# One gather in fifty-six moved from GpSimd to single-row DMAs of SyncE in a graph network kernel

## The chip, the cores and the metric

The kernel runs on one core of one Trainium2 chip. The metric is the device time of one execution in microseconds, as the median of several runs. The profile is of one such execution.

## The reference

The inputs are 12500 nodes with 64 features each (`x`) and 200000 edges (`src`, `dst`), sorted by `dst`. Two blocks follow, each a residual: `x = x + block(relu(layernorm(x)))`.

The first block is two graph convolutions, the part that the change touches:

```
def gcn_conv(x, edge_index, W, b, num_nodes):
    ...
    norm = dinv[src] * dinv[dst]
    h = x @ W
    msg = h[src] * norm[:, None]
    out = jax.ops.segment_sum(msg, dst, num_segments=num_nodes)
    return out + b
h = jax.nn.relu(gcn_conv(x, edge_index, W1, b1, n))
out = jax.nn.relu(gcn_conv(h, edge_index, W2, b2, n))
```

The second block computes `relu([x[src], x[dst]] @ W1 + b1) @ W2 + b2` for every edge and takes the mean over the edges of each target node.

## The kernel before, in words

**Tiles and groups.** Edges are cut into tiles of 128 (one edge per partition) and groups of `GT` = 8 tiles. There are `G` = 196 groups, the last with three tiles. Since edges are sorted by target, one group's targets fall into a window of 128 nodes. For each group TensorE multiplies the eight tiles of gathered source rows (128 edges x 64 features) with one-hot matrices (128 edges x 128 targets) into PSUM, and VectorE adds the 128-column result into the accumulator `acc` at the group's window (`add_window`, line 757). There are three such passes over all groups: `conv1`, `conv2` and `edge`. A convolution gathers rows of 64 floats (256 bytes) from a table in device memory that the stage before has stored, the edge pass rows of 128 floats.

**Where a convolution's rows come from.** Of a full group's eight tiles, GpSimd gathers seven, tile by tile, with one indirect DMA each of 128 rows (`gather_group`, line 537). They go into one of `SLOTS` = 8 buffers, `gath[:, s]` with s = group mod 8. GpSimd may start on a group when VectorE has staged its indices (`stage`, line 760), which happens as soon as the group eight before has been added; so GpSimd can be up to eight groups ahead. The eighth tile (`COL_TILE` = 7) is fetched on chip: the table is also held transposed in SBUF (`u_cols`), and VectorE (56 of the 128) and ScalarE (72) copy one column per edge into `cols` (lines 796 and 1043). The column's address comes from a register: each engine loads 16 addresses at a time from `col_idx` (line 336). TensorE turns the finished columns into rows (line 1256) and ScalarE copies these to SBUF (`b_win`, line 1049). Columns are copied three groups ahead.

**SyncE in a convolution.** Once every four groups it waits until VectorE and ScalarE have used the older half of `col_idx` and reloads it (`load_indices`, line 437). Once every round of eight groups it also stores one chunk of a table that is computed beside the pass: in `conv1` a chunk of the second table at slot 7 (line 430), in `conv2` a chunk of the source table at slot 3 (line 466). Otherwise it is idle.

**Order.** Every engine runs its own written order over the groups: `for_groups` is a loop over rounds of eight slots, with `body(g, s)` for each group, and small pieces of later stages (`chunk`) hung in at fixed slots (line 1220 is the chunk's product on TensorE). Engines meet through semaphores alone. `added[p]` starts at 2 and counts the groups added; TensorE's wait for gathers is a list of pairs (semaphore, value) that `conv_sums` hands to `sum_group` (line 1237 holds its matrix products, all of them behind all waits). The next thing in TensorE's order behind a group's sum is `turn_columns` for the next group. ScalarE's order in a group is: copy the turned rows of the next group, then its 72 columns for the group three ahead.

**Before the first convolution** SyncE loads edges and nodes; some of these loads are of one partition, the smallest 256 bytes (line 395). In the edge pass SyncE loads two things per group with computed addresses, the window of the target table (line 481) and the group's targets (line 483).

Of the kernel before, what the change touches and what calls it, by code (L numbers as in the profile page):

```python
# [8 lines left out]
I32 = mybir.dt.int32  # L9
# [4 lines left out]
P = 128  # L14
# [5 lines left out]
GT = 8  # L20
GE = GT * P
SLOTS = 8
# [6 lines left out]
TABLE_PIECE = 5  # L29
EARLY = 8  # L30
COL_TILE = GT - 1
COL_BUFS = 4
COL_AHEAD = 3
HALF = SLOTS // 2
BY_DVE = 56
BY_COLS = P
VALUES = 16
CONVS = ("conv1", "conv2")
# [3 lines left out]
def gnn_program(nc, x, src, dst, w1, b1, w2, b2, ew1, eb1, ew2, eb2, out):  # L42
    N, D = x.shape
# [5 lines left out]
    G = -(-E // GE)  # L49
# [16 lines left out]
    assert CHUNKS % 2 == 1 and CHUNKS % TABLE_PIECE == 0 and NP >= N + W and G % DG == 0  # L66
    assert DSTEPS % 2 == 1 and 2 * DSTEPS < NB
    HALVES = -(-(G - 1) // HALF)
    assert AHEAD < N // CN and CB * H == 512 and MAIN + SLOTS < G
    assert COL_AHEAD < COL_BUFS and G % HALF == 0  # L70

    u_tab = {p: nc.dram_tensor(f"{p}_table", (NP, D), F32, kind="Internal").ap() for p in CONVS}
# [5 lines left out]
    addr_row = nc.dram_tensor("column_addresses", (G, GE), I32, kind="Internal").ap()  # L78
    extra_row = nc.dram_tensor("group_extra_windows", (G,), F32, kind="Internal").ap()

    def tiles(g):

        return LAST_TILES if isinstance(g, int) and g == G - 1 else GT

    def has_columns(p, g):

        return p in CONVS and not (isinstance(g, int) and g >= G - 1)

    def pool_tiles(p, g, s):

        return COL_TILE if has_columns(p, g) else tiles(g)

    def pool_count(p, g, s):

        each = 16 * (COL_TILE if p in CONVS else GT)
        return uses(g, s, SLOTS) * each + 16 * pool_tiles(p, g, s)

    def column_use(p, g):

# [10 lines left out]
    def uses(g, s, ring):  # L110

        return g // ring if isinstance(g, int) else (g - s % ring) // ring

    with ExitStack() as ctx:
        def sb(name, shape, dt=F32):
            return ctx.enter_context(nc.sbuf_tensor(name, shape, dt))

        def sem(name):
            return ctx.enter_context(nc.semaphore(name))
# [5 lines left out]
        gath = sb("gath", [P, SLOTS, GT, H])  # L125
# [27 lines left out]
        b_rows = hidden[:, :, 0:CB, :]  # L153
        u_cols = acc[D:2 * D, :]
        u_bytes = u_cols.bitcast(U8)
        U_BASE = nc.lookup_mloc(acc).addr + D * PARTITION_STRIDE
        cols = hidden[D:2 * D, 0, 0:COL_BUFS, :]
        col_idx = hidden[0:1, 1, :, :].bitcast(I32).rearrange("a (h s) e -> a h s e", h=2)
# [10 lines left out]
        chunk_sums = sb("chunk_sums", [P, CN])  # L169
        ordered = sb("ordered", [1, 1], I32)  # L170
        select = sb("select", [U, WU, P])
        deg_stage = sb("deg_stage", [U, 2, HG * WU])
        far_col, far_hi = sb("far_col", [P, GT]), sb("far_hi", [P, GT], BF16)
        rel_rows_b = sb("rel_rows_b", [P, RE], BF16)
# [34 lines left out]
        added = {p: sem(f"added_{p}") for p in PASSES[1:]}  # L209
        slot_ready = {p: sem(f"slot_ready_{p}") for p in PASSES[1:]}  # L210
        gathered = {p: [sem(f"gathered_{p}_{s}") for s in range(SLOTS)] for p in PASSES[1:]}
        any_turn = sem("any_turn")
        col_idx_loaded = [sem(f"col_idx_loaded_{k}") for k in range(2)]
        cols_by_dve, cols_by_act = sem("cols_by_dve"), sem("cols_by_act")
        cols_turned, col_rows_ready = sem("cols_turned"), sem("col_rows_ready")
        pass_done = sem("pass_done")
        rows_ready = {p: sem(f"rows_ready_{p}") for p in PASSES[1:]}
# [116 lines left out]
        def load_addresses(eng, row):  # L334

            _, values = nc.values_load_multi_w_load_instructions(  # L336
                row, engines=[eng.engine], min_val=U_BASE, max_val=U_BASE + 4 * (N - 1),
                skip_runtime_bounds_check_because="sources are nodes, at most N - 1")
            return [nc.s_assert_within(v - U_BASE, 0, 4 * (N - 1), skip_runtime_bounds_check_because=
                                       "sources are nodes, at most N - 1") for v in values]  # L340
# [42 lines left out]
        def _(sp):  # L383
# [48 lines left out]
            def fetch_rows(p):  # L432
                consumed = CONVS.index(p) * (G - 1)

                def load_indices(g, s):
                    half = index_half(p, s) % 2
                    sp.dma_start(col_idx[0:1, half], addr_row[bass.ds(g, HALF), COL_TILE * P:].unsqueeze(0)
                                 ).then_inc(col_idx_loaded[half], 16)

                def body(g, s):  # L440
                    if s % HALF == 0 and not (isinstance(g, int) and g + HALF >= G):
                        sp.wait_ge(cols_by_dve, g + consumed + HALF + 1)
                        sp.wait_ge(cols_by_act, g + consumed + HALF + 1)
                        sp.sem_inc(any_turn, 1)
                        load_indices(g + HALF, s + HALF)
                if consumed:
                    sp.wait_ge(cols_by_dve, consumed + HALF + 1)
                    sp.wait_ge(cols_by_act, consumed + HALF + 1)
                    sp.wait_ge(table_stored[p], 16 * STORES[p])
                load_indices(0, 0)  # L450
                return body

            sp.wait_ge(rel_stored, 48)
# [696 lines left out]
        def _(pe):  # L1150

            pe.wait_ge(consts_made, 1)
            for rows, ready, turned, banks in (
# [4 lines left out]
                for j in range(2 * GT):  # L1158
                    last = pe.transpose(banks[j // 4][:, j % 4 * R:(j % 4 + 1) * R],
                                        rows[0:R, j * P:(j + 1) * P], ident[0:R, 0:R])  # L1160
# [31 lines left out]
            for q in range(WU):  # L1192
                last = pe.matmul(ps_z[:, 0, 0:NB], select[:, q, :],
                                 deg.rearrange("l (b q) -> l q b", q=WU)[:, q, :],
                                 start=(q == 0), stop=(q == WU - 1))
# [33 lines left out]
            def sum_group(p, g, s, weights, waits):  # L1229
                k, n = s % 2, tiles(g)  # L1230
                for what, value in waits:
                    pe.wait_ge(what, value)
                pe.wait_ge(onehot_ready[p], g + 1)
                pe.wait_ge(added[p], g + 1)
                for c in range(n):
                    lhs = weights(c)
                    last = pe.matmul(ps_a[0:lhs.shape[1], k, 0:W], lhs, onehot[:, k, c, :],  # L1237
                                     start=(c == 0), stop=(c == n - 1))
                last.then_inc(summed[p], 1)
# [19 lines left out]
            def conv_sums(p, chunk=None):  # L1259
                def body(g, s):  # L1260
                    waits, rows = [(gathered[p][s], pool_count(p, g, s))], lambda c: gath[:, s, c, 0:D]
                    if has_columns(p, g):
                        k = column_buffer(p, s, COL_BUFS)
                        waits.append((col_rows_ready, column_use(p, g) + 1))
                        rows = lambda c: gath[:, s, c, 0:D] if c < COL_TILE else col_rows[:, k, :]
                    sum_group(p, g, s, rows, waits)
                    turn_columns(p, g + 1, (s + 1) % SLOTS)
                turn_columns(p, 0, 0)
                for_groups(pe, body, chunk)

                def sweep_conv(g, n, j):
                    pe.wait_ge(sw[p]["gathered"], n * (16 * GT) + 16 * GT)
                    sweep_sum(p, n, lambda c: gath[:, 0, c, 0:D])
                sweep(pe, sweep_conv)
                pe.wait_ge(pass_done, PASSES.index(p) + 1)
# [128 lines left out]
```

## Time and profile before

| | us |
|---|---|
| median of three runs | 5649.64 |
| lowest and highest run | 5644.03, 5651.69 |
| the profiled execution | 5644.12 |
| its span (first to last instruction) | 5642.3 |
| mean granted TensorE clock in it | 0.667 of full speed |

The span has three large parts: to about 170 us the setup (degrees, normalisation, first table), to about 1880 us `conv1`, to about 3607 us `conv2`, and then the edge pass. Times of the trace are microseconds from the start of the span. "Busy" is the time in which an engine executes a data instruction; register operations, branches, semaphores and the issue of DMAs by SyncE are not in it, but have rows of their own where a line of the kernel is asked for, with the sequencer's name (SPq for SyncE's). "Issue" as a releaser means that the engine waited for nothing that the profile shows. For a wait on several semaphores the releaser named is the last of them by the profile.

### The profile page before, as it was taken

What the parts mean: (1) busy time and instruction counts of PE and PEld (TensorE: products, weight loads), DVE (VectorE), ACT (ScalarE), POOL (GpSimd) and SP (SyncE); (2) the same over time, 40 slices, a digit from 0 to 9 for tenths busy, and PEclk for the clock granted to TensorE, in tenths of its full rate; (3) what the DMA queues carried; (4) which work ended last, traced back from release to release, by engine and by line L of the source; (5) the groups of instructions that cost most, each with busy time, mean ns of one, the idle gap of its engine ahead of it and who ended that gap; (6) DMA issues with size and microseconds to landing.
All of it is one profiled execution on the core that took longest, in us unless ns stands there. A gap on an engine that the chain in (4) does not pass through costs nothing.

```text
span 5642.3 us, 109792 instructions
## 1 busy us (share of the span) xinstructions
PE 2942.4 (52%) x15876; PEld 2663.3 (47%) x15877; DVE 3090.6 (55%) x25008; ACT 3299.6 (58%) x29212; POOL 4123.0 (73%) x4416
## 2 busy tenths in 40 slices
PE   4454444444444455555545555676555555555555
PEld 3344444444444344444444444565555555555555
DVE  5576666666666477776666667443333333333333
ACT  4898888888888699999988889421111111111111
POOL 2677777777777677777777777577777777777776
PEclk9656565555556665555555555577777777777787
DMA  2211111111111111111111111233333333333332
GB/s 51 45 29 30 30 30 30 31 30 30 30 30 30 27 28 31 32 32 32 32 34 32 32 32 31 68 105 85 84 85 86 85 86 86 86 86 86 86 86 75
DMA packets 275429, 292.60 MB, mean 52 GB/s; under 512 B 129044, under 2 KB 180386, under 8 KB 274358
## 3 DMA queue, kind: packets, MB, share of 16 engines
q0 software_dynamic: 137568, 192.36, 14.0%
q1 hardware_dynamic: 136012, 94.14, 5.9%
q14 instruction: 653, 5.35, 0.3%
q8 instruction: 28, 0.46, 0.0%
q10 hardware_dynamic: 1168, 0.30, 0.0%
HBM read 261.61 MB, written 24.87 MB: 51 GB/s over the span
## 4 chain that ended last, share of the span: by engine, by line
POOL 58%; issue 21%; ACT 12%; DVE 3%; PE 2%; ACTq 1%; DVEq 1%; DMA 1%; POOLq 1%; SPq 0%
POOL gath L537 58%; ACT hidden L1043 10%; ACTq L336 1%; PE ps_a L1237 1%; DVE hidden L796 1%; PE ps_z L1220 0%; DVEq L336 0%; DVEq L373 0%; PE ps_a L1172 0%; ACT b_win L1049 0%; DVE hi_hot L665 0%; DVE onehot L616 0%; PE ps_z L1210 0%; POOLq L543 0%; ACT acc L1037 0%
## 5 line engine op out<-in xcount | busy, mean ns | idle before, releaser
L537 POOL DMA_INDIRECT gath<-conv_table,idx x2736 | 2582.1, 944 | 883.0 <-issue 830.2
L1043 ACT ACTIVATE hidden<-acc 64x4 uint8 x28080 | 2762.9, 186 | 244.7 <-issue 235.0
L1237 PE MATMUL ps_a<-onehot,gath 128*64 128x128 f32 x5472 | 1243.2, 419 | 1498.8 <-DMA gath<-conv_table,idx 1076.6
L796 DVE TENSOR_REDUCE hidden<-acc 64x4 uint8 x21840 | 1589.4, 165 | 793.9 <-issue 791.8
L537 POOL DMA_INDIRECT gath<-source_table,idx x1563 | 1510.9, 967 | 509.2 <-issue 475.7
L1237 PEld LDWEIGHTS ps_a<-onehot,gath 128*64 128x64 f32 x5472 | 1098.4, 224 | 1563.9 <-issue 930.2
L1136 ACT ACTIVATE hidden<-hidden 128x1024 f32<-128x1024 f32 x196 | 206.6, 1054 | 1690.3 <-DVE hidden L913 1690.3
L1348 PE MATMUL ps_e<-b_win,onehot_t 128*128 128x128 f32 x3126 | 657.8, 396 | 813.5 <-DVE onehot_t L901 813.5
L1348 PEld LDWEIGHTS ps_e<-b_win,onehot_t 128*128 128x128 f32 x3126 | 611.3, 300 | 849.9 <-issue 470.1
L913 DVE TENSOR_TENSOR hidden<-ps_e,gath 128x1024 f32<-128x1024 f32 x196 | 239.4, 1221 | 1258.5 <-DMA gath<-source_table,idx 1243.2
L744 DVE TENSOR_TENSOR onehot<-ps_a,rel_col 128x1024 f32<-128x1024 f32 x588 | 715.2, 1216 | 123.3 <-issue 114.8
L1237 PE MATMUL ps_a<-onehot,hidden 128*128 128x128 f32 x3126 | 458.8, 310 | 1.8 <-ACT hidden L1136 1.8
L1237 PEld LDWEIGHTS ps_a<-onehot,hidden 128*128 128x128 f32 x3126 | 451.9, 230 | 2.7 <-ACT hidden L1136 2.7
L757 DVE TENSOR_TENSOR acc<-ps_a,acc 64x128 f32 (+1 forms) x588 | 163.6, 278 | 189.6 <-PE ps_a L1237 188.6
L1237 PE MATMUL ps_a<-onehot,b_win 128*64 128x128 f32 x780 | 229.9, 395 | 0.0
L1237 PEld LDWEIGHTS ps_a<-onehot,b_win 128*64 128x64 f32 x780 | 165.8, 221 | 0.0
L1049 ACT ACTIVATE b_win<-ps_e 128x64 f32<-128x64 f32 x390 | 85.2, 219 | 135.0 <-issue 78.0
L901 DVE TENSOR_SCALAR onehot_t<-rel_bc,pidx 128x1024 f32<-128x1024 bf16 x196 | 149.8, 764 | 18.8 <-DMA rel_bc<-relative_targets_bf 9.8
L1256 PE MATMUL ps_e<-ident,hidden 64*128 64x64 f32 x390 | 131.8, 338 | 19.5 <-ACT hidden L1043 19.5
L1256 PEld LDWEIGHTS ps_e<-ident,hidden 64*128 64x128 f32 x390 | 65.2, 167 | 135.7 <-issue 135.7
L1220 PE MATMUL ps_z<-w_sb,chunk_sums 64*128 64x64 f32 x352 | 75.1, 380 | 81.2 <-ACT chunk_sums L1027 81.2
L760 DVE COPY idx<-src_col 128x8 int32 (+1 forms) x588 | 105.1, 182 | 13.4 <-DMA conv_table<-t_sb 12.3
(131 smaller groups left out, 1163.3 us busy)
## 6 DMA issues: line engine op xcount, KB each, us to landing
rel_bc<-relative_targets_bf SPq DMA_DIRECT2D x196, 256.0 KB
gath<-conv_table,idx POOLq DMA_INDIRECT x2736, 2.4
gath<-source_table,idx POOLq DMA_INDIRECT x1563, 2.5
b_win<-target_table SPq DMA_DIRECT2D x196, 64.0 KB
source_table<-onehot_t SPq DMA_DIRECT2D x25, 256.0 KB, 2.5
target_table<-hidden SPq DMA_DIRECT2D x25, 256.0 KB, 2.5
conv_table<-t_sb SPq DMA_DIRECT2D x5, 640.0 KB, 7.7
conv_table<-t_sb SPq DMA_DIRECT2D x25, 128.0 KB, 2.0
```

The lines of the kernel that those rows point to most:

```text
L537: pool.indirect_dma_start(out=gath[:, s, c, 0:width], out_offset=None, in_=table, in_offset=bass.IndirectOffsetOnAxis(ap=idx[:, s, c:c + 1 ...
L744: dve.tensor_tensor(onehot[:, k, 0:n, :], ps_iota[:, k, :].unsqueeze(1).to_broadcast([P, n, W]), rel_col[:, bass.ds(g * GT, n)].unsqueeze( ...
L757: dve.tensor_tensor(window, ps_a[0:rows, k, 0:W], window, ALU.add).then_inc(added[p], 1)
L760: dve.tensor_copy(idx[:, s, :], src_col[:, bass.ds(g * GT, GT)]).then_inc(slot_ready[p], 1)
L796: columns = column_steps(dve, lambda out, col: dve.tensor_reduce(out.unsqueeze(2), col.unsqueeze(2), AX_X, ALU.max), p, 0, BY_DVE, cols_by ...
L901: dve.tensor_scalar(onehot_t[:, k, :], rel_bc[:, k, :], pidx[:, 0:1], None, ALU.is_equal).then_inc(onehot_t_ready, 1)
L913: dve.tensor_tensor(hidden[:, k, 0:n, :], ps_e[:, k, 0:n * H].rearrange("p (c f) -> p c f", f=H), gath[:, s, 0:n, :], ALU.add).then_inc(me ...
L1043: columns = column_steps(act, lambda out, col: act.activation(out, col, ACT.Copy), p, BY_DVE, BY_COLS, cols_by_act)
L1136: act.activation(rows, rows, ACT.Relu).then_inc(hidden_ready, 1)
L1237: last = pe.matmul(ps_a[0:lhs.shape[1], k, 0:W], lhs, onehot[:, k, c, :], start=(c == 0), stop=(c == n - 1))
L1256: pe.transpose(ps_e[0:BY_COLS, k, 0:D], cols[:, column_buffer(p, s, COL_BUFS), 0:BY_COLS], ident[D:2 * D, D:2 * D]).then_inc(cols_turned, 1)
L1348: last = pe.matmul(ps_e[:, k, c * H:(c + 1) * H], onehot_t[:, k, c * P:(c + 1) * P], b_win[:, k, :], start=True, stop=True)
```

## The change

In each round of eight groups of both convolutions, tile 6 of the group in slot 7 (`ROW_SLOT`, `ROW_TILE`) is no longer gathered by GpSimd. SyncE fetches its 128 rows instead, each with a DMA of its own of one row (256 bytes), 16 rows beside each of the round's eight groups. The addresses are read from the list that the column copies use too. They are loaded to one partition (`row_idx`, in the space of `select`) in two halves, and from there 16 at a time into registers. SyncE waits at slot 0 until the group before has been added (the tile's last reader), and at slots 0 and 4 for the half's indices. TensorE's sum of the slot-7 group waits for both halves' rows as well. GpSimd issues six gathers for slot 7 and seven for the others, and 55 instead of 56 in a round. Rounds 0 to 23 of each pass are changed; the last four groups have no slot 7.

```diff
+ROW_SLOT, ROW_TILE = SLOTS - 1, GT - 2
...
+    ROW_TURNS = (G - 1) // SLOTS
+    assert P == SLOTS * VALUES and (G - 1) % SLOTS < ROW_SLOT
...
     def pool_tiles(p, g, s):
 
+        if p in CONVS and s == ROW_SLOT:
+            return ROW_TILE
         return COL_TILE if has_columns(p, g) else tiles(g)
...
+    def has_rows(p, g):
+
+        return p in CONVS and not (isinstance(g, int) and g // SLOTS * SLOTS + ROW_SLOT >= G - 1)
...
+        u_flat = {p: u_tab[p].rearrange("n d -> (n d)") for p in CONVS}
...
+        row_idx = select[:, :, :].rearrange("u q p -> u (q p)")[0:1, 0:P].bitcast(I32)
...
+                def load_row_indices(first, h):
+                    at = h * (P // 2)
+                    group = first + ROW_SLOT
...
+                    sp.dma_start(row_idx[:, at:at + P // 2],
+                                 addr_row[bass.ds(group, 1), ROW_TILE * P + at:ROW_TILE * P + at + P // 2]
+                                 ).then_inc(row_idx_loaded[h], 16)
+
+                def fetch_part(g, s):
+                    turn = CONVS.index(p) * ROW_TURNS + uses(g, s, SLOTS)
+                    h = s // HALF
+                    if s == 0:
+                        sp.wait_ge(added[p], g + 2)
+                        sp.sem_inc(any_turn, 1)
+                    if s % HALF == 0:
+                        sp.wait_ge(row_idx_loaded[h], turn * 16 + 16)
+                        sp.sem_inc(any_turn, 1)
+                    at = s * VALUES
+                    for j, node in enumerate(load_addresses(sp, row_idx[0:1, at:at + VALUES])):
+                        sp.dma_start(gath[at + j:at + j + 1, ROW_SLOT, ROW_TILE, 0:D],
+                                     u_flat[p][bass.ds(node * (D // 4), D)].rearrange("(a d) -> a d", a=1)
+                                     ).then_inc(rows_fetched[h], 16)
+                    if s % HALF == HALF - 1 and not (isinstance(g, int) and g // SLOTS + 1 >= ROW_TURNS):
+                        load_row_indices(g - s + SLOTS, h)
+
                 def body(g, s):
                     if s % HALF == 0 and not (isinstance(g, int) and g + HALF >= G):
...
                         load_indices(g + HALF, s + HALF)
+                    if has_rows(p, g):
+                        fetch_part(g, s)
...
                 load_indices(0, 0)
+                for h in range(2):
+                    load_row_indices(0, h)
                 return body
...
+                    if s == ROW_SLOT:
+                        turn = CONVS.index(p) * ROW_TURNS + uses(g, s, SLOTS)
+                        waits += [(half, turn * (8 * P) + 8 * P) for half in rows_fetched]
                     sum_group(p, g, s, rows, waits)
```

## Rows read from the trace of the kernel before

**Rows 1.** The page: busy time and share of the span.

```profile
PE 2942.4 (52%) x15876; PEld 2663.3 (47%) x15877; DVE 3090.6 (55%) x25008; ACT 3299.6 (58%) x29212; POOL 4123.0 (73%) x4416
```

**Rows 2.** By stretch: stretch, us, GpSimd busy (gathers), TensorE clock, DMA share, GB/s.

```profile
300.00:1860.00 1560.00, 1179.07 (x1251) 0.60 0.13 30
...
2100.00:3500.00 1400.00, 1058.09 (x1121) 0.59 0.14 32
```

**Rows 3.** Chain of waits in 1000:1878, 2400:2700 and 2700:3000, by line.

```profile
by line: POOL gath L537 74.3%; issue 24.9%; POOLq L543 0.3%; DMA gath<-conv_table,idx 0.3%; POOLq L544 0.2%; POOLq L282 0.1%; POOLq L318 0.0%; POOLq L319 0.0%
...
by line: ACT hidden L1043 58.6%; ACTq L336 8.5%; issue 8.1%; PE ps_a L1237 5.3%; DVE hidden L796 5.1%; PE ps_z L1220 3.3%; DVEq L336 1.7%; ACT b_win L1049 1.2%; ACT chunk_sums L1027 1.1%; ACT chunk_sums L998 1.0%; ACT onehot_t L1075 1.0%; D
by line: POOL gath L537 36.9%; ACT hidden L1043 26.4%; issue 17.5%; DVE hidden L796 3.8%; ACTq L336 3.8%; PE ps_a L1237 3.0%; DVEq L336 1.6%; PE ps_z L1220 1.3%; DVE t_sb L813 0.6%; ACT b_win L1049 0.6%; ACT chunk_sums L998 0.5%; DVE onehot
```

**Rows 4.** The same chain in 2350:2565, TensorE's chunk product (start, us).

```profile
2355.34 1.96 PE ps_z L1220 x8
...
2560.06 1.96 PE ps_z L1220 x8
```

**Rows 5.** Timeline: both passes' first and last steps (start, us, instruction).

```profile
182.90 0.59 ACT L1037 ACTIVATE acc<-ps_e 64x512 f32<-64x512 f32 x1
...
1874.61 3.25 PE L1237 MATMUL ps_a<-onehot,gath 128*64 128x128 f32 x14 [5.06 <-DMA gath<-conv_table,idx]
...
1878.43 0.28 DVE L757 TENSOR_TENSOR acc<-ps_a,acc 64x128 f32 x1 [8.20 <-PE ps_a L1237]
1879.80 0.28 DVE L757 TENSOR_TENSOR acc<-ps_a,acc 64x128 f32 x1 [1.09 <-PE ps_a L1237]
...
1922.47 0.59 ACT L1037 ACTIVATE acc<-ps_e 64x512 f32<-64x512 f32 x1
...
3606.57 0.28 DVE L757 TENSOR_TENSOR acc<-ps_a,acc 64x128 f32 x1 [1.41 <-PE ps_a L1237]
```

**Rows 6.** Line 395 on SyncE: issue ns min/median/max, first and last start.

```profile
L395 SPq DMA_DIRECT2D gath<-in_src x4: 247/252/253, 22.0 to 22.9; - x4
```

**Rows 7.** Lines 481 and 483 on SyncE, then both in one group's timeline.

```profile
L481 SPq FUSED_REGOPS  x196: 46/51/51, 3681.2 to 5607.5; - x196
L481 SPq MOVE b_win<-target_table x196: 29/29/37, 3681.3 to 5607.5; - x196
...
L483 SPq FUSED_REGOPS  x184: 37/37/43, 3681.8 to 5484.9; - x184
...
4403.81 0.33 SPq L481 DMA_DIRECT2D b_win<-target_table  x1
4404.32 0.33 SPq L483 DMA_DIRECT2D rel_bc<-relative_targets_bf  x1
```

**Rows 8.** Register loads: 16 or 8 values (line 336), one value (line 296).

```profile
L336 ACTq TENSOR_LOAD <-hidden x1950: 542/1018/1345, 183.6 to 3585.4; - x195
...
L296 SPq TENSOR_LOAD <-ordered x6: 274/564/779, 168.9 to 5609.2; - x6
```

**Rows 9.** SyncE's other DMAs in the convolutions, with a table store's registers.

```profile
L437 SPq DMA_DIRECT2D hidden<-column_addresses x98: 577/594/754, 168.1 to 3526.3; - x98
...
L466 SPq DMA_DIRECT2D source_table<-onehot_t x25: 372/403/419, 2140.3 to 3633.2; - x25
...
L430 SPq FUSED_REGOPS  x21: 79/79/93, 363.5 to 1755.8; - x21
L430 SPq ALU_OP  x21: 32/33/36, 363.6 to 1756.0; - x21
```

**Rows 10.** DMA queues, and issues with KB and median us to landing.

```profile
q1 hardware_dynamic: 136012, 94.14, 5.9%
...
gath<-conv_table,idx POOLq DMA_INDIRECT x2736, 2.4
...
conv_table<-t_sb SPq DMA_DIRECT2D x25, 128.0 KB, 2.0
```

**Rows 11.** Timeline in the second convolution: TensorE behind turned columns.

```profile
2405.10 3.22 PE L1237 MATMUL ps_a<-onehot,gath 128*64 128x128 f32 x14 [1.66 <-ACT b_win L1049]
```

More of the change, by code:

```diff
@@ L89, in pool_tiles @@
     def pool_tiles(p, g, s):
+        if p in CONVS and s == ROW_SLOT:
+            return ROW_TILE
         return COL_TILE if has_columns(p, g) else tiles(g)
     def pool_count(p, g, s):
-        each = 16 * (COL_TILE if p in CONVS else GT)
-        return uses(g, s, SLOTS) * each + 16 * pool_tiles(p, g, s)
+        return uses(g, s, SLOTS) * (16 * pool_tiles(p, 0, s)) + 16 * pool_tiles(p, g, s)
+    def has_rows(p, g):
+        return p in CONVS and not (isinstance(g, int) and g // SLOTS * SLOTS + ROW_SLOT >= G - 1)
     def column_use(p, g):
@@ L214, in gnn_program @@
         cols_by_dve, cols_by_act = sem("cols_by_dve"), sem("cols_by_act")
+        row_idx_loaded = [sem(f"row_idx_loaded_{h}") for h in range(2)]
+        rows_fetched = [sem(f"rows_fetched_{h}") for h in range(2)]
         cols_turned, col_rows_ready = sem("cols_turned"), sem("col_rows_ready")
@@ L438, in load_indices @@
                                  ).then_inc(col_idx_loaded[half], 16)
+                def load_row_indices(first, h):
+                    at = h * (P // 2)
+                    group = first + ROW_SLOT
+                    if not isinstance(group, int):
+                        group = nc.s_assert_within(group, 0, G - 1, skip_runtime_bounds_check_because=
+                                                   "the loop ends before the last rounds")
+                    sp.dma_start(row_idx[:, at:at + P // 2],
[17 more added lines that the diff above has]
+                        load_row_indices(g - s + SLOTS, h)
                 def body(g, s):
```

## Prediction

> **What bounds the kernel now.** I read the busy shares first [rows 1]: GpSimd is busy for 73% of the span and no engine is near full, so the shares alone name no bound. The work by stretch comes second [rows 2]: between 300 and 1860 us GpSimd issues 1251 gathers in 1560 us, one every 1.247 us, and between 2100 and 3500 us 1121 in 1400, one every 1.249. With seven gathers per group and 56 per round of eight groups, a round takes 56 x 1.248 = 69.9 us. Third, the chain of waits [rows 3]: in the first convolution it is GpSimd's gathers (74%) and its own issue gaps (25%) from end to end. In the second it runs through ScalarE's column copies until somewhere in 2700 to 3000 us and through GpSimd after that. The shares there, 37% GpSimd where the first convolution has 74%, put the crossing at half of that stretch, about 2850 us. ScalarE's own round in the second convolution is the distance of successive chunk products on the chain [rows 4]: (2560.06 - 2355.34) / 3 = 68.24 us, only 1.7 us under GpSimd's. The edge pass is untouched. All this says what a faster GpSimd is worth; whether SyncE can carry what it is handed decides the sign.
>
> **The change, part by part.**
>
> *Removed from GpSimd.* One gather per round, 24 rounds in each convolution: its part of a round falls from 69.9 to 55 x 1.248 = 68.6 us, 30 us per pass. In the first convolution all 30 us are on the path. In the second the next thing late is ScalarE: from 2850 us to the last add at 3607 us [rows 5] are 10.8 rounds, in which ScalarE gains 10.8 x 1.66 = 18 us on GpSimd, so GpSimd's 30 us shorten the pass by 18. If SyncE keeps up, the change is worth -48 us.
>
> *Added to SyncE, per row.* A row is a DMA of 256 bytes at a computed address. The nearest rows for the DMA itself are four one-partition loads at the start, the smallest 256 bytes: 252 ns median, 247 to 253 [rows 6]. For the address: every DMA of SyncE with a computed address is preceded by a fused register operation (37 or 51 ns) and a move (29 ns), and two such DMAs in a row start at 4403.81 and 4404.32, 0.51 us apart, of which 0.333 is the DMA [rows 7]. So the rest, gaps included, is 0.18 us; that was with the 37 ns operation. Scaling a loaded value is the other case (51 ns), so 0.195. One row: 0.252 + 0.195 = 0.447 us; a round has 128, 57.2 us. Bounds from the same rows: 0.435 with the short operation, 0.46 with 10 ns more.
>
> *Added to SyncE, per group.* One register load of 16 addresses. ScalarE's loads of 16 take 1.018 us (the 0.542 is its load of eight) and I price SyncE's the same [rows 8]; with gaps 1.08, in a round 8.6 us. SyncE's loads that come straight behind a DMA are slower, however: one value takes it 0.274 at best, 0.564 in the median and 0.779 at worst [rows 8], so 0 to 0.5 us more. I take 0.2 for each of eight, 1.6 us, and keep 0 and 4.0 as ends.
>
> *Added and moved past, per round.* The new loads of row indices sit behind the fourth and eighth part, one DMA of 0.25 plus its registers, 0.45 us; the column-index load between the halves costs 0.594 plus registers and its waits, 1.1 us [rows 9]; the two waits at slot 0 about 0.3 us (estimate). What SyncE does behind the last part (row indices, the table store, the loop's end, the next column indices, together some 2.3 us) lies beside the wait below.
>
> *The added wait.* At slot 0 SyncE waits until the previous round's slot 7 has been added, for that frees the one tile it fills. TensorE in turn waits for all 128 rows before slot 7's sum. So SyncE's round is a closed ring, not a queue that may run ahead: start, 128 rows, landing, sum, add, start. A small write of SyncE lands 2.0 us after issue [rows 10], 1.55 beyond the last row's own slot. From the landing to the end of the add: the product starts at 1874.61, VectorE's add starts at 1878.43 and takes 0.28 [rows 5], 4.1 us; 0.1 to wake. The tail is 5.75 us.
>
> *The sum for a round:* 57.2 + 8.6 + 1.6 + 0.3 + 0.45 + 1.1 + 5.75 = 75.0 us, against GpSimd's 68.6 and 69.9 before. The 0.6 us store of the source table at slot 3 of the second convolution [rows 9] makes that 75.6. The ring is then the bound. Nobody hides it: GpSimd runs up to eight slots ahead and stops, ScalarE and VectorE three groups ahead. Behind TensorE's new wait stands the turning of the next group's columns, which ScalarE's copy waits for.
>
> *The sum for the kernel.* The ring starts once the sums are initialised, at 184 and 1924 us [rows 5], and runs 24 times: group 191 is added at 184 + 24 x 75.0 = 1984 in the first pass. Groups 192 to 195 follow at about 5.4 us for a group (sum 3.7 [rows 5]; turn and copy 1.7 [rows 11]), the last of three tiles less, 17 us: 2001, where it was 1880.1, +121 us. Second: 1924 + 24 x 75.6 + 17 = 3755, where it was 3606.9, +148 us. Together +269 us. The profiled execution took 5644.1 us and would take 5913; the median of the runs, 5649.6, is 5.5 above it, which gives **5919 us**.
>
> *A rule against the change.* Rows show the sixteen DMA engines 13% busy in the convolutions [rows 2] while a gather lands 2.4 us after issue and the next is issued after 1.25: issue time bounds, not transfer. The Trainium skill, page "DMA: Bandwidth & Descriptors", section "Issuing engines are not separate DMA queues", holds that issuing from several engines saves only the time of issue, usually small beside the transfer. By that rule the sum would be 5650 us, the case of no change below; the trace disagrees, since a gather's issue is what repeats every 1.25 us.
>
> **The rivals.**
>
> *SyncE keeps up: faster.* If the register move or its gap falls away, a row costs 0.252 + 0.135 = 0.387 us and the ring 67.3 us, under 68.6. The limit lies at (68.6 - 17.8) / 128 = 0.397 us a row, 0.409 without the slow loads. Then GpSimd and ScalarE set the end: 5650 - 48 = **5602 us**. For it: the smallest static DMAs take only 0.25 us. Against it: all 196 window loads have both register operations [rows 7].
>
> *No change.* Between the two, a row of 0.40 to 0.41 us: ring and old GpSimd round are equal, 5650 us; a narrow case. It is also what comes out where transfers and not their issue are the limit, against which the 13% of [rows 2] stand.
>
> *Address arithmetic is longer.* The table stores compute a chunk's address with three register operations of 79, 33 and 29 ns [rows 9]. With those a row costs 0.55 us, a round 87.9, and the time is 5919 + 48 x 12.9 = 6538 us. For it: subtracting the buffer's base and scaling are two steps. Against it: a loaded value that is scaled needs one fused operation [rows 7].
>
> *The rows queue on one DMA engine.* If each row's 2.0 us [rows 10] ran in series, a round would be 256 us and the kernel some 8,700 us longer than forecast, 14,600 us. Against it: the packets of SyncE's queue took 5.9% of sixteen engines for 136012 packets [rows 10], 39 ns each, so 256 packets a round are 10 us on one engine. [...] No row here shows the engine of a packet.
>
> *The change is not in effect.* It fills in rounds 0 to 23 of both passes unconditionally, so I give this nothing.
>
> **How the numbers follow.** Ring as the bound at about 75 us: 0.66. Longer arithmetic: 0.08. One DMA engine: 0.02. SyncE keeps up: 0.19. No change: 0.05. A measurement of this kernel tells about 0.2% (11 us) from no change. So faster 0.19, same 0.05, slower 0.76. The likeliest case's own range: low, rows of 0.435 and no slow loads, a round of 71.9 (second 72.5), +47 and +74, 5771 us; high, rows of 0.46 and 4.0 us of slow loads, 79.1 (79.7), +219 and +247, 6116 us. The ring case alone leaves a third out, so the range reaches down over no change to the faster case at 5602 with a few us of play, and leaves the longer arithmetic out: 5595 to 6120.
>
> **What the profile of the changed kernel would show.** Right: SyncE's rows start 0.45 us apart in runs of 16, with a load of 1.0 to 1.4 us between; in each round TensorE's slot-7 sum waits for a DMA into the gather buffer issued by SyncE, and its starts are 75 us apart; GpSimd shows waits for VectorE's staging copy of over 300 us in the convolutions (now next to none outside their starts); the chain runs through SyncE. Wrong: rows under 0.41 us apart, GpSimd still issuing every 1.25 us through both passes, and the first convolution ending near 1850 us. The size is wrong if the load of 16, the tail or the row differ; each 0.01 us of a row is 61 us of the total, each us of a round 48.

## Result

| | median, us | ratio to before, 95% interval |
|---|---|---|
| before | 5647.4 (four runs beside it) | |
| after | 5848.23 (5847.88 to 5849.76) | 1.0356 [1.0338, 1.0374] |

The kernel is slower by 201 us. The forecast was 5919 us with a range of 5595 to 6120, slower with a chance of 0.76: the right side, and the right mechanism in the second convolution. In the first, a cost that the sum left out made SyncE's own queue the bound. One large term of the sum was off in size.

**The page of the changed kernel.** Busy shares, the chain of waits by engine and line, and the issues:

```profile
span 5848.0 us, 129216 instructions
PE 2883.9 (49%) x15876; PEld 2606.1 (45%) x15877; DVE 3077.3 (53%) x25008; ACT 3297.4 (56%) x29212; POOL 4085.6 (70%) x4368
...
SPq 39%; POOL 25%; issue 25%; ACT 4%; PE 3%; DVE 2%; DMA 1%; ACTq 1%; DVEq 1%; POOLq 0%
SPq L473 29%; POOL gath L580 25%; SPq L348 8%; ACT hidden L1086 3%; PE ps_a L1280 2%; SPq L449 1%; DMA gath<-conv_table 1%; ACT acc L1080 0%; ACTq L348 0%; SPq L458 0%; DVEq L385 0%; PE ps_a L1215 0%; DVE hi_hot L708 0%; DVE onehot L659 0%; PE ps_z L1253 0%
...
gath<-conv_table SPq DMA_DIRECT2D x6144, 0.2 KB
```

Every engine's busy share fell [rows 1 for before]; the time went to a sequencer that no busy share shows. SyncE's queue, with the row DMAs (line 473) and the register loads (line 348), is the largest piece of the chain, where before there was GpSimd in the first convolution and ScalarE, then GpSimd in the second [rows 3]. Inside each convolution SyncE's lines are some two thirds of the chain, and most of the rest is called issue. The chain by line, in 1000:1900 and in 2100:3700:

```profile
by line: SPq L473 52.1%; issue 29.5%; SPq L348 13.6%; SPq L449 2.1%; SPq L458 0.8%; SPq L442 0.8%; PE ps_a L1280 0.4%; SPq L294 0.2%; DMA gath<-conv_table 0.2%; SPq L469 0.1%; SPq L441 0.1%; SPq L483 0.1%; SPq L466 0.1%; SPq L298 0.1%; SPq 
...
by line: SPq L473 50.2%; issue 23.5%; SPq L348 13.1%; PE ps_a L1280 4.7%; ACT hidden L1086 3.3%; DMA gath<-conv_table 1.6%; SPq L449 1.1%; SPq L509 0.6%; ACTq L348 0.5%; SPq L458 0.4%; DVE acc L800 0.3%; SPq L469 0.1%; SPq L508 0.1%; ACT ch
```

**One round.** SyncE passes line 467, its wait for the add, once a round; its rows in 1000:1850 and 2300:3500 (duration ns, first and last start):

```profile
L467 SPq EVENT_SEMAPHORE  x12: 17/17/17, 1001.9 to 1820.8; - x12
...
L467 SPq EVENT_SEMAPHORE  x17: 17/17/17, 2316.6 to 3495.5; - x17
```

A round is (1820.8 - 1001.9) / 11 = 74.4 us in the first convolution and (3495.5 - 2316.6) / 16 = 73.7 in the second, where it was 69.9. The pieces of SyncE's work, over the whole run:

```profile
L473 SPq FUSED_REGOPS  x6144: 46/46/58, 184.4 to 3783.1; - x199
L473 SPq MOVE gath<-conv_table x6144: 29/29/39, 184.5 to 3783.2; - x199
L473 SPq DMA_DIRECT2D gath<-conv_table x6144: 218/225/309, 184.5 to 3783.2; - x199
...
L348 SPq TENSOR_LOAD <-select x384: 1139/1237/1479, 183.2 to 3775.2; - x192
```

And the end of a round in the timeline (SyncE, then all engines around it):

```profile
1065.85 3.15 SPq L473 DMA_DIRECT2D gath<-conv_table  x8
1069.19 0.23 SPq L458 DMA_DIRECT2D select<-column_addresses  x1
1069.99 0.44 SPq L442 DMA_DIRECT2D conv_table<-t_sb  x1
1075.65 0.68 SPq L449 DMA_DIRECT2D hidden<-column_addresses  x1
...
1070.04 3.22 PE L1280 MATMUL ps_a<-onehot,gath 128*64 128x128 f32 x14 [15.15 <-DMA gath<-conv_table]
1073.83 0.28 DVE L800 TENSOR_TENSOR acc<-ps_a,acc 64x128 f32 x1 [11.00 <-PE ps_a L1280]
```

Eight rows take 3.15 us, so a row is (3.15 - 0.225) / 7 = 0.418 us. TensorE starts slot 7's sum at 1070.04, having stood idle for 15.15 us until the rows came; its add ends at 1074.11. SyncE could use the tile from then on, but between its table store at 1069.99 (0.44 long) and the index load at 1075.65 there are 5.2 us with hardly an instruction. The rows by line (duration ns, start) show two gaps, 2.7 us behind the branch that jumps back and 2.0 us between the register operations ahead of the index load:

```profile
L294 SPq COMPARE_BRANCH  x1: 50/50/50, 1070.6 to 1070.6; - x1
L294 SPq FUSED_REGOPS  x1: 51/51/51, 1073.3 to 1073.3; - x1
...
L449 SPq FUSED_REGOPS  x1: 66/66/66, 1073.5 to 1073.5; - x1
L449 SPq MOVE hidden<-column_addresses x1: 37/37/37, 1075.6 to 1075.6; - x1
```

The DMA queue called "instruction" moves 8 KB a packet (5.35 MB in 653). It has more packets than before, and one of them falls within each of the two gaps. The whole run before and after, then after in 1070.7:1073.2 and in 1073.6:1075.5:

```profile
q14 instruction: 653, 5.35, 0.3%
...
q14 instruction: 920, 7.54, 0.4%
...
q14 instruction: 1, 0.01, 0.8%
...
q14 instruction: 1, 0.01, 1.0%
```

The same holds for every such gap of over 1.4 us in 1000:1800 (20 gaps) and in 2380:3500 (16, all at the jump), and behind the jump the packet starts 0.9 to 1.3 us after the branch each time. That points to SyncE waiting for its next instructions there; the queue's rows do not name the engine that they are for.

**What SyncE waits for.** In the first convolution SyncE comes to the wait for the add after the add is done: asked for 1000:1850, no wait of SyncE is listed. In the second it waits in every round (2300:3500; us in all, times, longest):

```profile
SPq L467 <- DVE acc L800: 18.4, 17, 1.3
```

GpSimd now waits for its slots, and TensorE for the rows (us in all, times, longest; GpSimd's waits for this copy were 53.1 us before):

```profile
PE ps_a L1280 <- DMA gath<-conv_table: 496.5, 46, 17.4
...
POOL gath L580 <- DVE idx L803: 305.0, 154, 60.7
```

**Where the 201 us lie.** The last adds of the two convolutions, for comparison with [rows 5]:

```profile
1980.20 0.28 DVE L800 TENSOR_TENSOR acc<-ps_a,acc 64x128 f32 x1 [0.56 <-PE ps_a L1280]
...
3805.10 0.28 DVE L800 TENSOR_TENSOR acc<-ps_a,acc 64x128 f32 x1 [0.37 <-PE ps_a L1280]
```

The first convolution ends at 1980.5 instead of 1880.1, +100 us, and the second, 3805.4 instead of 3606.9, adds 98 more.

### The profile page after: what moved, and what is told of

Read it like the earlier page. It is cut to its first block, busy times and chain, and to the rows that moved or that the text cites. A ratio compares the mean times of both kernels' runs of the same rounds, so it can differ in the third digit from the quotient of the medians.

```text
span 5848.0 us, 129216 instructions
## 1 busy us (share of the span) xinstructions
PE 2883.9 (49%) x15876; PEld 2606.1 (45%) x15877; DVE 3077.3 (53%) x25008; ACT 3297.4 (56%) x29212; POOL 4085.6 (70%) x4368
## 3 DMA queue, kind: packets, MB, share of 16 engines
q1 hardware_dynamic: 148492, 95.76, 5.9%
## 4 chain that ended last, share of the span: by engine, by line
SPq 39%; POOL 25%; issue 25%; ACT 4%; PE 3%; DVE 2%; DMA 1%; ACTq 1%; DVEq 1%; POOLq 0%
SPq L473 29%; POOL gath L580 25%; SPq L348 8%; ACT hidden L1086 3%; PE ps_a L1280 2%; SPq L449 1%; DMA gath<-conv_table 1%; ACT acc L1080 0%; ACTq L348 0%; SPq L458 0%; DVEq L385 0%; PE ps_a L1215 0%; DVE hi_hot L708 0%; DVE onehot L659 0%; PE ps_z L1253 0%
## 5 line engine op out<-in xcount | busy, mean ns | idle before, releaser
L580 POOL DMA_INDIRECT gath<-conv_table,idx x2688 | 2539.2, 945 | 1078.3 <-issue 773.3
L1280 PE MATMUL ps_a<-onehot,gath 128*64 128x128 f32 x5472 | 1188.7, 404 | 1681.1 <-ACT b_win L1092 1033.6
L1280 PEld LDWEIGHTS ps_a<-onehot,gath 128*64 128x64 f32 x5472 | 1047.8, 215 | 1747.6 <-issue 850.3
L1263 PEld LDWEIGHTS ps_z<-w_sb,chunk_sums 64*128 64x128 f32 x352 | 71.5, 299 | 108.8 <-issue 104.9
```

Source lines behind the costliest of these rows:

```text
L580: pool.indirect_dma_start(out=gath[:, s, c, 0:width], out_offset=None, in_=table, in_offset=bass.IndirectOffsetOnAxis(ap=idx[:, s, c:c + 1 ...
```

## Experiments

The profile after leaves three candidates for the round: SyncE's own instructions, its pauses where the loop jumps back, and the ring (SyncE waits for the add, TensorE for the rows). Each run below but the control takes one or more of them away. Rounds of the experiments are read from the once-a-round table stores of SyncE, a row each.

**1. SyncE's work alone (sp_alone).** GpSimd gathers seven tiles in slot 7 too, and nobody waits for the rows.

```diff
-        if p in CONVS and s == ROW_SLOT:
-            return ROW_TILE
...
-                        sp.wait_ge(added[p], g + 2)
...
-                        sp.dma_start(gath[at + j:at + j + 1, ROW_SLOT, ROW_TILE, 0:D],
+                        sp.dma_start(gath[at + j:at + j + 1, ROW_SLOT, ROW_TILE, D:2 * D],
...
-                        waits += [(half, turn * (8 * P) + 8 * P) for half in rows_fetched]
```

> GpSimd gathers all seven tiles again, and SyncE does its whole row work beside it, into columns 64 to 127 of the tile, which no convolution reads; it no longer waits for the previous round's add, and TensorE no longer waits for the rows. Only the reload of column indices, in the same SyncE queue, still ties SyncE to the others. Theory 'issue' (SyncE's own instructions fill the round): SyncE's rounds stay at 74.4 us in the first convolution and about 73 in the second (the pause at the loop's end, 4.7 us, stays), 5820 to 5850 us in all. Rival 'ring' (the wait for the tile's last reader and TensorE's wait for the rows set the round): with both gone the time returns to 5647 us, +-15.

Measured: 5748.47 us, 1.0172 [1.0152, 1.0193]. Neither theory's number: half of the loss stays. The table stores of SyncE, one a round (first and last start), give (1715.4 - 910.1) / 11 = 73.2 us a round in the first and (3237.6 - 2365.4) / 12 = 72.7 in the second convolution, so SyncE alone is over GpSimd's 69.9:

```profile
L440 SPq DMA_DIRECT2D conv_table<-t_sb x12: 442/444/450, 910.1 to 1715.4; - x12
...
L505 SPq DMA_DIRECT2D source_table<-onehot_t x13: 442/446/447, 2365.4 to 3237.6; - x13
```

The total is lower than that theory's because a pass no longer waits for a last set of rows: at the first convolution's last add SyncE is still fetching.

```profile
1928.34 1.47 SPq L468 DMA_DIRECT2D gath<-conv_table  x4
1929.01 0.28 DVE L798 TENSOR_TENSOR acc<-ps_a,acc 64x128 f32 x1 [0.56 <-PE ps_a L1278]
```

That end and the shorter round explain the first pass: 1980.5 became 1929.3 (24 rounds x 1.2 us are 29 of the 51). SyncE waits neither in this round nor in after's. What changed is the instructions in the loop, and with them the pauses: the second one is gone, and only 3.2 us lie between the table store's end and the index load, not 5.2:

```profile
1129.37 0.45 SPq L440 DMA_DIRECT2D conv_table<-t_sb  x1
1133.06 0.69 SPq L447 DMA_DIRECT2D hidden<-column_addresses  x1
```

**2. One DMA for each part (one_dma).** Leaves out the right rows: each part fetches 16 consecutive table rows.

```diff
-                    for j, node in enumerate(load_addresses(sp, row_idx[0:1, at:at + VALUES])):
-                        sp.dma_start(gath[at + j:at + j + 1, ROW_SLOT, ROW_TILE, 0:D],
...
+                    load_addresses(sp, row_idx[0:1, at:at + VALUES])
+                    sp.dma_start(gath[at:at + VALUES, ROW_SLOT, ROW_TILE, 0:D], u_tab[p][at:at + VALUES, :]
+                                 ).then_inc(rows_fetched[h], 16)
```

> As after, but each part of 16 rows is one DMA of 16 consecutive table rows at a constant address (so the tile holds other rows than the edges want); the register loads of 16 addresses, all waits and the six gathers of slot 7 stay. Theory 'issue': SyncE's round falls by 8 x 15 rows x 0.417 = 50 us to some 25, the ring is hidden, and the time is what GpSimd and ScalarE leave, 5647 - 48 = 5600 us (5590 to 5615). Rival 'ring': the two waits cost the same as after, so it stays above 5700 us. It also measures what the change would be worth if SyncE cost nothing.

Measured: 5591.01 us, 0.9894 [0.9874, 0.9913]. One thing of the expectation does not hold: the register loads did not stay. With no row using the addresses, the trace has no load of line 348 on SyncE, here and in run 3, where after has 384. So the run takes away the issues, their register work and the loads together. The waits and the ring are still there and cost nothing once this work is gone.

**3. 128 DMAs from constant rows (fixed_rows).** Fetches constant rows, one DMA each.

```diff
-                                     u_flat[p][bass.ds(node * (D // 4), D)].rearrange("(a d) -> a d", a=1)
+                                     u_tab[p][at + j:at + j + 1, :]
```

> As after, 128 DMAs of one row each, but from constant table rows, so without the fused register operation and the move ahead of each (the tile holds other rows than the edges want). Loads of 16 addresses, waits and gathers stay as in after. Theory 'issue': a row falls from 0.417 to 0.225 plus one gap of 0.04 = 0.27 us, the round from 74.4 to about 56 us, hidden behind GpSimd's 68.6: 5600 us (5590 to 5615). Rival 'one DMA engine': 6144 transfers of one partition are served at their own rate whatever their address; the round stays near 74 us and the time at 5840.

Measured: 5586.27 us, 0.9885 [0.9865, 0.9905]. The same number of transfers of the same size to one partition each, without the register work:

```profile
L473 SPq DMA_DIRECT2D gath<-conv_table x6144: 205/244/382, 184.5 to 3502.2; - x199
```

The issue itself is no shorter (0.244 us against 0.225). What went is most of the 0.19 us of register operations and gaps at each row, and the eight loads of 1.24 us a round. The rows now start (14.12 - 0.244) / 48 = 0.29 us apart, and SyncE waits 16 us a round for the add (timeline; waits in 1000:1850):

```profile
1094.99 14.12 SPq L473 DMA_DIRECT2D gath<-conv_table  x49
...
SPq L467 <- DVE acc L800: 191.1, 12, 16.2
```

So the DMA engines take such transfers faster than SyncE issues them with computed addresses, and the rival of rows queueing on a slow DMA engine is out.

**4. SyncE written out (sp_written).** The passes of SyncE without their loops.

```diff
+        def written_out(eng, body, chunk=None, behind=BEHIND):
+
+            flag = is_ordered(eng) if chunk else None
+            for g in range(G):
+                body(g, g % SLOTS)
+                if chunk and g % SLOTS in chunk and behind <= g // SLOTS < AHEAD + behind:
+                    with eng.If(flag > 0):
+                        chunk[g % SLOTS](g // SLOTS - behind, g // SLOTS * SLOTS)
...
-            for_groups(sp, fetch_rows("conv1"), {SLOTS - 1: lambda c, g: store_table(c, 0)})
+            written_out(sp, fetch_rows("conv1"), {SLOTS - 1: lambda c, g: store_table(c, 0)})
```

> As after, but SyncE's two convolution passes are written out (no loop), so there is no jump back at the end of a round, where SyncE now pauses 2.7 us and 2.0 us a little later. Theory 'the pauses belong to the jump and lie on the path in the first convolution': SyncE's own work falls to 69.7 us a round, and what is left is the ring (start to add of slot 7), 72.3 us in the first convolution, -2.1 x 24 = -50 us, and nothing in the second, where the ring already closes at 73.7: 5798 us. If the ring had no part, both passes would fall to 69.7: 5848 - 113 - 96 = 5639 us. If the pauses are something else than the jump: 5848.

Measured: 5765.66 us, 1.0202 [1.0185, 1.0219]: 83 us less than after, 50 expected. The table stores of SyncE, the first and the last of 12 and of 13 rounds:

```profile
L451 SPq DMA_DIRECT2D conv_table<-t_sb x12: 433/434/434, 901.1 to 1689.3; - x12
...
L518 SPq DMA_DIRECT2D source_table<-onehot_t x13: 404/404/405, 2364.3 to 3232.2; - x13
```

That is 71.7 us a round in the first convolution and 72.3 in the second. In the first, after's round of 74.4 less the 2.1 us by which SyncE came late to the add leaves a ring of 72.3. Now SyncE waits for the add there too (us in all, times, longest):

```profile
SPq L476 <- DVE acc L809: 192.9, 46, 8.1
```

4.2 us a wait. So in the first convolution the pauses had been hiding the ring, not adding to it in full. I had expected nothing in the second, and its rounds gave 1.4 us each. The last rows of a round there, of after and of this run, show where they lie:

```profile
2383.03 1.89 SPq L473 DMA_DIRECT2D gath<-conv_table  x5
...
2396.15 2.31 SPq L482 DMA_DIRECT2D gath<-conv_table  x6
```

From passing the wait for the add to the end of the last row's issue are 2384.9 - 2316.6 = 68.3 us in after and 2398.5 - 2331.6 = 66.9 here; from there to the next passing are 5.2 and 5.5. So the 1.4 us are in the filling of the tile, not in the pause at the jump, which lies beside the wait for the add. The loop's own register operations are in after's rows and not in this run's (a table store here has none); how much of the 1.4 us is theirs is not shown.

**5. Alone and written out (alone_written).** The edits of 1 and 4 together.

> sp_alone (seven gathers, nobody waits for the rows) with SyncE's passes written out as well: neither the ring nor the pauses of the jump are left, only SyncE's instructions. Theory 'three parts add up: SyncE's instructions 67.5 us a round (sp_written's 71.7 less its 4.2 us of waiting for the add), pauses 5.7, ring': SyncE fits under GpSimd's 69.9 us of 56 gathers, so GpSimd bounds again and the time is 5650 us (5635 to 5665). Rival 'SyncE's 6144 DMAs or their packets slow the others down': the round stays above 71 us and the time above 5680.

Measured: 5650.8 us, 1.0001 [0.9991, 1.0011]. All 6144 row DMAs and their loads run beside the old gathers, and no cost can be measured. Contention between the transfers is out.

**6. Two buffers (two_buffers).** SyncE and TensorE written out, odd rounds' rows in the half of the tile that a convolution leaves free.

```diff
-                        sp.wait_ge(added[p], g + 2)
+                        sp.wait_ge(added[p], max(g - SLOTS, 0) + 2)
...
-                        sp.dma_start(gath[at + j:at + j + 1, ROW_SLOT, ROW_TILE, 0:D],
+                        sp.dma_start(gath[at + j:at + j + 1, ROW_SLOT, ROW_TILE, turn % 2 * D:turn % 2 * D + D],
```

> sp_written with the rows of odd rounds in columns 64 to 127 of the tile and TensorE's passes written out too, so that SyncE's wait for the add is one round looser and never closes the ring; GpSimd has 55 gathers a round. Theory 'SyncE's instructions are 67.5 us a round and only pauses and ring lifted them over GpSimd's 68.6': the round falls from 71.7 to 68.6 and the time to what fixed_rows gave, 5590 us (5580 to 5605), 1.1% under the kernel before. Rival 'SyncE's own round is nearer 70 once nothing waits': 5630 to 5670 us. Rival 'no gain from the ring': 5766.

Measured: 5593.61 us, 0.9902 [0.9887, 0.9917]. Against run 4 the second buffer alone (with TensorE written out, which run 8 shows to be free) is worth 172 us: 3.4 us a round in the first convolution, 4.1 in the second.

```profile
L451 SPq DMA_DIRECT2D conv_table<-t_sb x12: 433/434/434, 934.8 to 1685.7; - x12
...
L518 SPq DMA_DIRECT2D source_table<-onehot_t x14: 404/404/405, 2405.2 to 3292.2; - x14
```

The rounds are 68.3 and 68.2 us. SyncE's row DMAs are still 41% of the chain in 1000:1850, so it just fits, and no more:

```profile
by line: SPq L482 41.3%; issue 24.8%; POOL gath L589 18.1%; SPq L357 10.8%; SPq L458 1.3%; DVE hidden L848 0.9%; PE ps_a L1289 0.5%; SPq L467 0.5%; SPq L451 0.5%; DMA gath<-conv_table,idx 0.3%; DVEq L357 0.3%; DMA gath<-conv_table 0.2%; SPq
```

**7. One tile in ten groups (every_10).** 19 row tiles in a pass, one buffer of their own, the eight parts beside eight of ten groups; SyncE, TensorE and GpSimd written out.

```diff
-    ROW_TURNS = (G - 1) // SLOTS
+    ROW_TURNS = (G - 1) // EVERY
...
-        return p in CONVS and not (isinstance(g, int) and g // SLOTS * SLOTS + ROW_SLOT >= G - 1)
+        return p in CONVS and g % EVERY == EVERY - 1 and g // EVERY < ROW_TURNS
...
-                    if has_rows(p, g):
+                    if g % EVERY < SLOTS and g // EVERY < ROW_TURNS:
                         fetch_part(g, s)
```

> The row tile comes once in ten groups instead of once in eight (19 tiles in a pass, not 24), into one buffer of its own (columns 64 to 127), its eight parts beside eight of the ten groups; SyncE, TensorE and GpSimd have their convolution passes written out. SyncE's work is 67.5 us plus reloads in 87 us and the ring has two groups of slack. Theory: no wait on SyncE's rows is left, and the gain is 19/24 of fixed_rows' 62 us: 5650 - 49 = 5600 us (5590 to 5612). Rival 'a round of SyncE's rows delays even when it fits, by the DMA engines': over 5620.

Measured: 5599.01 us, 0.9912 [0.9899, 0.9926], as expected, and with slack that run 6 does not have: SyncE waits 16 us a round for the add (1000:1850).

```profile
SPq L474 <- DVE acc L807: 143.5, 9, 19.2
```

**8. The control (before_written).** The kernel before with SyncE, TensorE and GpSimd written out.

> The kernel before with the convolution passes of SyncE, TensorE and GpSimd written out and nothing else changed: the control for the kernels above. Theory: GpSimd issues every 1.25 us either way and its jump costs nothing, so 5650 us, +-11 (no change). Rival 'writing out is itself the gain': under 5630.

Measured: 5648.04 us, 0.9996 [0.9987, 1.0005]. Writing out is no gain by itself.

**9 and 10. Fewer issues, all else as after (seven_fewer, fifteen_fewer).** Loops, single buffer and all waits stay. The last eight (or all sixteen) row DMAs of a round's last part are one DMA of consecutive rows, which are not the edges'.

```diff
+                    fewer = 8 if s == ROW_SLOT else 0
+                    if fewer:
+                        sp.dma_start(gath[P - fewer:P, ROW_SLOT, ROW_TILE, 0:D], u_tab[p][P - fewer:P, :]
+                                     ).then_inc(rows_fetched[h], 16)
```

> As after, with its loops and its single buffer; in the last part of each round the last eight row DMAs are one DMA of eight consecutive table rows (those eight rows are not the edges'), so SyncE issues seven DMAs fewer a round. Theory 'a row costs its issue': 7 x 0.417 = 2.9 us off each of 48 rounds, 5848 - 140 = 5708 us (5695 to 5722). Rival 'a fixed cost of the added waits sets most of it': over 5780.

> The same with all 16 rows of the last part in one DMA, fifteen issues fewer: 15 x 0.417 = 6.3 us, so SyncE's round would be 68.1 us in the first convolution and 67.4 in the second, just under GpSimd's 68.6. Theory: the bound changes over to GpSimd and ScalarE, and the time stops near 5600 us (5590 to 5615), not at 5848 - 300 = 5548. Rival: over 5650.

Measured: 5667.91 us, 1.0038 [1.0024, 1.0051], and 5587.98, 0.9893 [0.9864, 0.9921]. Fifteen issues fewer in a round turn the loss into the full gain. With them goes one register load a round, as in run 2:

```profile
L348 SPq TENSOR_LOAD <-select x336: 1142/1232/1476, 183.3 to 3513.2; - x168
```

So SyncE's work falls by 15 x 0.417 + 1.24 = 7.5 us a round and not by 6.3. Seven fewer were worth 180 us, not 140:

```profile
L442 SPq DMA_DIRECT2D conv_table<-t_sb x12: 443/449/449, 952.2 to 1718.1; - x12
...
L513 SPq DMA_DIRECT2D source_table<-onehot_t x14: 442/446/447, 2376.5 to 3292.8; - x14
```

The second convolution's round fell from 73.7 to 70.5 us, about the 2.9 expected. The first's fell from 74.4 to 69.6, 1.9 us more. In the trace of after there are two pauses a round in that pass, shown above; with seven DMAs fewer in the loop the second is gone and the first is not:

```profile
L294 SPq COMPARE_BRANCH  x1: 50/50/50, 1091.7 to 1091.7; - x1
L294 SPq FUSED_REGOPS  x1: 47/47/47, 1094.5 to 1094.5; - x1
...
L449 SPq FUSED_REGOPS  x1: 66/66/66, 1094.7 to 1094.7; - x1
L449 SPq MOVE hidden<-column_addresses x1: 29/29/29, 1094.8 to 1094.8; - x1
```

So where a pause lies depends on the instructions that the loop holds. That fits SyncE waiting for instructions, as the packets within the pauses do, and run 4, where no pause is left.

## Why the prediction was right, and where it was not

*The sign and the mechanism.* The sign is right. SyncE's rows take the place of GpSimd as the bound in both passes; runs 2, 3 and 10 show that SyncE's own work, issues with their register operations and loads, makes the difference, run 5 that the transfers do not, and run 6 that the closed ring, which the forecast put into the sum, is worth 172 us once the pauses are gone. The ring is the bound in the second convolution, as forecast, but not in the first.

*The row: 0.447 us forecast, 0.417 measured.* The two terms behave as the rows said, a fused operation, a move and the DMA. But a sustained run of one-row DMAs is issued in 0.225 us, not the 0.252 of [rows 6], and the operation takes 46 ns, not 51. This term is mis-sized by 0.03 x 128 = 3.8 us a round, 184 us over 48 rounds: the largest error, and by itself more than the whole miss of 71 us.

*The load of 16: 1.02 + 0.2 forecast, 1.237 measured.* Right.

*The tail: 5.75 us forecast.* Landing was too long. From the start of the last row's issue (1065.85 + 7 x 0.418 = 1068.78) to TensorE's start at 1070.04 are 1.3 us where I took 2.0, which [rows 10] have for a store of 128 KB and not for a small write; the sum and the add took 4.07 as forecast. The measured ring, 71.7 us in run 4, is the forecast 75.0 less 3.8 for the rows, within 0.5.

*The added path: the step that failed.* The sum held only the ring and called everything behind the last part (2.3 us) hidden beside the tail. The pauses, 4.7 us a round in the first convolution, were not in it. With them SyncE's queue alone takes 74.4 us and the ring some 72.3. So in the first convolution the bound of after is not the ring that I named but SyncE's own queue with its pauses: it reaches the wait at 1076.5, 2.4 us after the add. In the second there is only the pause at the jump, about 2.5 us. It fits beside the tail, SyncE waits for the add in every round, and the ring is the bound at 73.7 us.

That 75.0 came near 74.4 and 75.6 near 73.7 is in part luck, since errors of opposite sign stand behind both: the rows' 3.8 us too much and the landing's 0.7, against the 2.1 us by which the pauses outlast the ring in the first convolution, and against small work between the rows. The filling of the tile took 68.3 us in the second, where the terms ahead of the tail add up to 69.9 and would be 66.0 with the row as measured, so the small work was 2.3 us longer than I had it.

*The end of a pass.* Forecast +121 and +148 us, measured +100 and +98. In the first pass 24 rounds x 0.6 us account for 14 of the 21. In the second 24 x 1.9 = 46 of the 50.

*The worth of the change.* The rival "SyncE keeps up" was put at -48 us; runs 2, 3 and 10 gave -60 to -65. The cap of 18 us in the second convolution was mis-sized. Its end with GpSimd freed is not 24 rounds of ScalarE's 68.2: by the adds of slot 7 the last round is 64.5 us in fixed_rows, and the four groups behind it take 16.7 us where they took 28.0 before.

*A page's rule.* The Trainium skill, page "DMA: Bandwidth & Descriptors", section "Issuing engines are not separate DMA queues", calls the issue time that another engine saves usually small beside the transfer. For one row that is so here: 0.417 us against 1.3 us to its landing. But the landings overlap and the issues of one engine do not: 15 issues of 6144 / 48 = 128 in a round, with one register load, are worth 260 us (run 10 against after), while 6144 transfers that nobody waits for are worth nothing (run 5). The sum of 5650 us by that rule missed for this reason.

*The signs.* Rows 0.42 us apart and loads of 1.14 to 1.48 us are near what was named, TensorE waited for the rows 46 times in 48 rounds, and the chain runs through SyncE. GpSimd's waits for the staging copy are 305 us in the whole run, 274 of them in the convolutions, where over 300 was named. No sign named the pauses.

*One DMA engine.* This rival's price needed the rows to be served one after another at 2.0 us; run 3 issues them 0.29 us apart and is not held up. The packets support one engine for each row, though: SyncE's queue went from 136012 packets to 148492, two for each of the 6144 + 96 new small DMAs, too few to be spread over sixteen engines.

```profile
q1 hardware_dynamic: 148492, 95.76, 5.9%
```

## What to carry to other kernels

An idle sequencer is a resource with a price per instruction: before giving it small DMAs, multiply count by issue *and* register work, add the loads, and compare with the period of the engine that is to be relieved. Here 128 x 0.417 + 8 x 1.24 us was 63.3 of 68.6, which looks like a fit, and the rest (index reloads, waits, jump) broke it. A single buffer that is filled over a whole round makes a ring whose length is the fill plus everything to its release: two buffers, or a longer period as in run 7, each with SyncE's loops written out, turned the same idea from +3.6% to -1.0% and -0.9%. Two buffers with the loops kept were not tried. And an experiment in which the work is done but nobody waits for it separates the price of work from the price of waiting. When an experiment leaves out what used a value, look in its trace whether the instructions that made the value are still there: here the loads had gone.

## What the runs showed of the hardware that was not expected

- SyncE issues one-row DMAs of 256 bytes with computed addresses every 0.417 us, 6144 times, with no sign of a queue filling: the issue takes 225 ns in the median and 309 at most. With constant addresses the rows start 0.29 us apart and the median is 244 ns.
- A register load of 16 values takes SyncE 1.237 us between DMAs, where ScalarE's took 1.018 [rows 8].
- At the jump of this kernel's loops, with 128 row DMAs in a round, SyncE paused for 2.4 to 2.9 us, and in one of the two passes for some 1.9 us more shortly behind it. A packet of 8 KB on the instruction queue falls within each of these pauses, and with the loop written out neither pause is there.
